# Selective-scan inputs as matrix products into PSUM, in place of elementwise products with a broadcast B

## What was changed

The input of a scan step is now computed by PE. For each unit U is transposed to token-major tiles (UT). For each chunk and state, eight 128x128 diagonal matrices hold B of 128 tokens each (DIAG, 16 x 8 matrices, on DVE for the first chunk and on ACT for the other three). Step m multiplies each of the eight blocks of UT by its diagonal matrix, eight matmuls of 128x128 into one of two PSUM tiles, and the scan reads that tile as float32 from PSUM. The tiles that the y sums and PE's other products had used are rearranged: one tile for the sums (PY, two before) and one for all other products (PW, two before), whose uses stand in one fixed order (JOB). The other products are issued in pieces between the steps, and the projection comes one step later than its scan. BREP and its DMA are gone; CREP stays. `on_pool` is false for every state.

```diff
-        BREP = A.tile("BREP", N * L, BF16)
+        DIAG = A.tile("DIAG", N * L, BF16)
         CREP = A.tile("CREP", N * L, BF16)
         XS = [A.tile("XS0", KT * L, BF16)]
         DT = [A.tile(f"DT{i}", L, BF16) for i in range(2)]
-        U = [A.tile(f"U{i}", L, BF16) for i in range(2)]
+        U = A.tile("U", L, BF16)
+        UT = [A.tile("UT0", L, BF16)]
         DA = [A.tile(f"DA{i}", L, BF16) for i in range(4)]
         M.top = hln_end
         XS.append(M.tile("XS1", KT * L, BF16))
-        DBX = [M.tile(f"DBX{i}", L, BF16) for i in range(3)]
-        H = [M.tile(f"H{i}", L, BF16) for i in range(3)]
+        UT.append(M.tile("UT1", L, BF16))
+        HC = [M.tile(f"HC{i}", L, BF16) for i in range(3)]
+        H = [M.tile(f"H{i}", L, BF16) for i in range(4)]
         SPL = M.tile("SPL", L, F32)
         SPR = M.tile("SPR", L, F32)
         XZB = M.tile("XZB", L + 4, F32)
         XC = M.tile("XC", L, F32)
-        XCT = M.tile("XCT", L, F32)
         ZT = M.tile("ZT", L, BF16)
         WIN = [M.tile(f"WIN{i}", KT * 128, BF16) for i in range(3)]
...
+        LAG = 3
+        PY, PW = P2[2], P2[3]
+        PWB = PS[6][:, :].bitcast(BF16)
+
+        def on_pool(n):
+            return False
...
+            def b_by_token(c):
+                t.wait_ge(w_ev, JOB["bt", c])
+                for b in range(8):
+                    mm = t.transpose(PWB[:, b * 64:(b + 1) * 64], DBC[c % 2][:, b * 128:(b + 1) * 128], EYEB[0:64, 0:64])
+                mm.then_inc(w_mm, 1)
+
+            def u_by_token(u):
+                t.wait_ge(w_ev, JOB["ut", u])
+                t.wait_ge(dt_v, 2 * u + 2)
+                for b in range(8):
+                    mm = t.transpose(PWB[:, b * 128:(b + 1) * 128], U[:, b * 128:(b + 1) * 128], EYEB[:])
+                mm.then_inc(w_mm, 1)
+
+            def inject(m):
+                u, n = divmod(m, N)
+                c, dt = divmod(u, KT)
+                if n == 0:
+                    t.wait_ge(w_ev, JOB["ut", u] + 1)
+                if dt == 0:
+                    if c == 0:
+                        t.wait_ge(dg_v, n + 1)
+                    else:
+                        t.wait_ge(dg_s, N * (c - 1) + n + 1)
+                if m >= 2:
+                    t.wait_ge(sc_v, m - 1)
+                for b in range(8):
+                    o = (n * 8 + b) * 128
+                    mm = t.matmul(P2[m % 2][:, b * 128:(b + 1) * 128], UT[u % 2][:, b * 128:(b + 1) * 128],
+                                  DIAG[:, o:o + 128], start=True, stop=True)
+                mm.then_inc(bx_mm, 1)
...
+            def y_sum(m):
+                u, n = divmod(m, N)
+                if n == 0 and u >= 1:
+                    t.wait_ge(g_v, 2 * u)
+                wait_projected(t, m)
                 for half in range(2):
...
-                    mm = t.matmul(P2[u % 2][:, half * QC:(half + 1) * QC], EYEB[:],
-                                  DBX[m % 3][:, half * QC:(half + 1) * QC], start=(n == 0), stop=(n == N - 1))
+                    mm = t.matmul(PY[:, half * QC:(half + 1) * QC], EYEB[:],
+                                  HC[m % 3][:, half * QC:(half + 1) * QC], start=(n == 0), stop=(n == N - 1))
                 mm.then_inc(y_mm, 1)
...
+            for m in range(NU * N):
+                u, n = divmod(m, N)
+                if m + 1 < NU * N:
+                    inject(m + 1)
+                if n == 1 and u + 1 < NU:
+                    dt_product(u + 1)
+                if 3 <= n <= 6:
+                    part(u, 0, 4 * (n - 3), 4 * (n - 2))
+                if n == 8 and u + 1 < NU:
+                    u_by_token(u + 1)
+                if 9 <= n <= 11:
+                    part(u, 1, (0, 6, 11)[n - 9], (6, 11, 16)[n - 9])
+                if 13 <= n <= 15:
+                    in_product(("z", u), u // KT, (0, 6, 11)[n - 13], (6, 11, 16)[n - 13])
+                if m >= LAG:
+                    y_sum(m - LAG)
+            for m in range(NU * N - LAG, NU * N):
+                y_sum(m)
...
+            def ut_evict(u):
+                s.wait_ge(w_mm, JOB["ut", u] + 1)
+                if u >= 2:
+                    s.wait_ge(bx_mm, N * (u - 1))
+                s.copy(UT[u % 2][:], PWB[:, :]).then_inc(w_ev, 1)
+
+            def diag(c, n):
+                s.wait_ge(w_ev, JOB["bt", c] + 1)
+                s.wait_ge(bx_mm, (8 * c - 1) * N + n + 1)
+                for b in range(8):
+                    o = (n * 8 + b) * 128
+                    d = s.activation(DIAG[:, o:o + 128], EYEB[:], AF.Identity, scale=BTOK[c % 2][:, b * N + n:b * N + n + 1])
+                d.then_inc(dg_s, 1)
...
+                    for k in range(N):
+                        r = 4 + 7 * k // 4
+                        if c < 3 and dt == 7 and r == n:
+                            diag(c + 1, k)
+                        if c >= 1 and dt == 0 and r == 16 + n:
+                            diag(c, k)
+            z_silu(NU - 1)
...
-            def inject(m):
-                u, n = divmod(m, N)
-                c, dt = divmod(u, KT)
-                if n == 0:
-                    v.wait_ge(dt_v, 2 * u + 2)
-                if dt == 0 and n % 4 == 0:
-                    v.wait_ge(bc_in[n // 4], 32 * (c + 1))
-                if m >= 3:
-                    v.wait_ge(y_mm, m - 2)
-                v.tensor_mul(DBX[m % 3][:], U[u % 2][:], BREP[:, n * L:(n + 1) * L]).then_inc(bx_v, 1)
...
+            def diag(n):
+                v.wait_ge(w_ev, JOB["bt", 0] + 1)
+                for b in range(8):
+                    o = (n * 8 + b) * 128
+                    d = v.tensor_scalar(DIAG[:, o:o + 128], EYEB[:], BTOK[0][:, b * N + n:b * N + n + 1], None, ALU.mult)
+                d.then_inc(dg_v, 1)
 
             def scan(m):
                 u, n = divmod(m, N)
                 c, dt = divmod(u, KT)
-                v.wait_ge(bx_v, m + 1)
+                v.wait_ge(bx_mm, m + 1)
                 v.wait_ge(da_ok, m + 1)
+                if m >= 4:
+                    wait_projected(v, m - 4)
+                    c4 = (m - 4) // 128
+                    v.wait_ge(cy_ok, 128 * (c4 // 2) + ((m - 4) % 128 + 1 if c4 % 2 == 0 else 128))
+                k = m % 128
+                v.tensor_tensor_scan(H[m % 4][:], DA[m % 4][:], P2[m % 2][:, :],
+                                     ZEROB[:, 0:1] if c % 2 == 0 else CARRY[:, k:k + 1], ALU.mult, ALU.add).then_inc(sc_v, 1)
+
+            def project(m):
+                u, n = divmod(m, N)
+                c, dt = divmod(u, KT)
+                if dt == 0 and n % 4 == next(k for k in range(4) if not on_pool(4 * (n // 4) + k)):
+                    v.wait_ge(c_in[n // 4], 16 * (c + 1))
+                v.wait_ge(sc_v, m + 1)
                 if m >= 3:
-                    v.wait_ge(hc_v, m - 2)
-                    c3 = (m - 3) // 128
-                    v.wait_ge(cy_ok, 128 * (c3 // 2) + ((m - 3) % 128 + 1 if c3 % 2 == 0 else 128))
-                k = m % 128
-                v.tensor_tensor_scan(H[m % 3][:], DA[m % 4][:], DBX[m % 3][:],
-                                     ZEROB[:, 0:1] if c % 2 == 0 else CARRY[:, k:k + 1], ALU.mult, ALU.add).then_inc(sc_v, 1)
-
-            def project(m):
-                n = m % N
-                v.wait_ge(sc_v, m + 1)
-                v.tensor_mul(DBX[m % 3][:], H[m % 3][:], CREP[:, n * L:(n + 1) * L]).then_inc(hc_v, 1)
+                    v.wait_ge(y_mm, m - 2)
+                v.tensor_mul(HC[m % 3][:], H[m % 4][:], CREP[:, n * L:(n + 1) * L]).then_inc(hc_v, 1)
...
             def gate(u):
                 c, dt = divmod(u, KT)
                 xs = XS[c % 2][:, dt * L:(dt + 1) * L]
                 v.wait_ge(y_mm, N * (u + 1))
-                v.scalar_tensor_tensor(P2[u % 2][:, :], xs, MBC[c // 2][:, 2 * KT + dt:2 * KT + dt + 1], P2[u % 2][:, :],
+                v.scalar_tensor_tensor(PY[:, :], xs, MBC[c // 2][:, 2 * KT + dt:2 * KT + dt + 1], PY[:, :],
                                        ALU.mult, ALU.add).then_inc(g_v, 1)
                 v.wait_ge(g_v, 2 * u + 1)
-                v.wait_ge(z_ok, u + 1)
-                v.tensor_mul(xs, P2[u % 2][:, :], ZT[:]).then_inc(g_v, 1)
...
+            for n in range(4):
+                diag(n)
             for m in range(NU * N):
                 u, n = divmod(m, N)
-                c, dt = divmod(u, KT)
                 scan(m)
-                if m + 1 < NU * N:
-                    inject(m + 1)
-                project(m)
-                if n == 1 and u >= 1:
+                if m >= 1 and not on_pool((m - 1) % N):
+                    project(m - 1)
+                if n == LAG and u >= 1:
                     gate(u - 1)
-                if c < 3 and 1 <= dt <= 4 and n in (5, 11):
-                    conv(c + 1, 2 * (dt - 1) + (0 if n == 5 else 1))
-                if n == 8 and u + 1 < NU:
+                if n == 5 and u + 1 < NU:
                     step_size(u + 1)
-                if c >= 1 and dt == 0 and n in (4, 6, 11, 13):
```

(234 more changed lines are left out.)

156 lines of the change are left out of this document (54 added, 102 removed).

## The program it belongs to

```python
def _mamba(h, Win, Wconv, bconv, Wx, Wdt, bdt, Alog, Dp, Wout):
    x, z = jnp.split(h @ Win, 2, axis=-1)
    xp = jnp.pad(x, ((0, 0), (D_CONV - 1, 0), (0, 0)))
    x = sum((xp[:, k:k + h.shape[1], :] * Wconv[None, None, :, k] for k in range(D_CONV))) + bconv
    x = jax.nn.silu(x)
    dbc = x @ Wx
    dt = jax.nn.softplus(dbc[..., :DT_RANK] @ Wdt + bdt)
    Bm = dbc[..., DT_RANK:DT_RANK + D_STATE]
    Cm = dbc[..., DT_RANK + D_STATE:]
    A = -jnp.exp(Alog)
    dA = jnp.exp(dt[..., None] * A)
    dBx = dt[..., None] * Bm[:, :, None, :] * x[..., None]
    def step(hc, ins):
        dA_t, dBx_t, C_t = ins
        hc = dA_t * hc + dBx_t
        y = jnp.einsum('bdn,bn->bd', hc, C_t)
        return (hc, y)
    ...
    y = (y + Dp * x) * jax.nn.silu(z)
    return y @ Wout
```

## The kernel as it stood

| | |
|---|---|
| time, median of 3 | 4820.34 us (4816.73 to 4920.22) |
| profiled execution, its own time | 4817.04 us |
| its span, slowest core | 4815.1 us |
| DVE busy | 3308.3 us (69%) |
| PE busy, matmuls | 2447.2 us (51%) |
| PE busy, weight loads | 905.4 us (19%) |
| ACT busy | 1785.3 us (37%) |

### One profiled run, no edit

One profiled execution on the slowest core, in us unless ns is written; L12 is line 12 of the kernel. 1 busy time (PEld: TensorE's weight loads), 2 busy tenths in 40 slices (PEclk: granted clock), 3 DMA queues, 4 the chain that ended last, 5 costly groups with the idle time before them and its releaser, 6 DMA issues.

```text
span 4815.1 us, 36527 instructions; the slowest of 8 cores (4792.4 to 4815.1 us)
## 1 busy us (share of the span) xinstructions
PE 2447.2 (51%) x8656; PEld 905.4 (19%) x8656; DVE 3308.3 (69%) x3755; ACT 1785.3 (37%) x2718; POOL 227.0 (5%) x253
## 2 busy tenths in 40 slices
PE   5368766835997881443334443343434333434227
PEld 2023333402443330111101110011101000112113
DVE  0527666565323457599999999989999999333672
ACT  3245555221121115345444444444444443223202
POOL 1000110030000004000000000000000000000000
PEclk9588888957999996666656665666656555655556
DMA  3402443193445654300003000310003000311001
GB/s 83 41 1 18 36 42 33 14 90 86 144 145 113 119 92 148 101 11 12 7 36 90 11 11 4 101 31 11 8 35 88 5 5 5 105 31 35 1 0 70
DMA packets 214111, 242.83 MB, mean 50 GB/s; under 512 B 146737, under 2 KB 146929, under 8 KB 207697
## 3 DMA queue, kind: packets, MB, share of 16 engines
q0 software_dynamic: 144592, 93.03, 14.7%
q1 hardware_dynamic: 69314, 147.48, 9.1%
HBM read 273.88 MB, written 57.16 MB: 69 GB/s over the span
## 4 chain that ended last, share of the span: by engine, by line
DVE 42%; PE 27%; issue 17%; ACT 6%; DMA 5%; DVEq 1%; POOL 0%; ACTq 0%; SPq 0%; POOLq 0%
DVE H L1519 21%; PE PS L564 3%; DVE DBX L1525 2%; PE PS L929 2%; PE PS L916 2%; PE PS L919 2%; DMA W2E<-L_ffn_w 2%; PE PS L1289 2%; DVE XC L1479 2%; DVE YLN L371 2%; PE PS L352 1%; DVE X L1011 1%; PE PS L1658 1%; PE PS L832 1%; PE PS L466 1%
## 5 line engine op out<-in xcount | busy, mean ns | idle before, releaser
L1330 PE MATMUL PS<-DBX,EYEB 128*128 128x512 bf16 x1024 | 461.9, 550 | 1255.9 <-DVE DBX L1525 1255.5
L1411 ACT ACTIVATE DA<-DT,ACOL 128x1024 bf16<-128x1024 bf16 x512 | 580.6, 1146 | 379.0 <-DVE H L1519 376.6
L1519 DVE TENSOR_TENSOR_SCAN H<-DA,ZEROB,DBX 128x1024 bf16<-128x1024 bf16 x256 | 600.1, 2344 | 33.3 <-ACT CARRY L1415 32.6
L1519 DVE TENSOR_TENSOR_SCAN H<-DA,CARRY,DBX 128x1024 bf16<-128x1024 bf16 x256 | 600.2, 2344 | 19.0 <-ACT DA L1411 18.4
L1289 PE MATMUL PS<-HLN,WIN 128*128 128x512 bf16 x1024 | 322.9, 485 | 127.3 <-DMA WXB<-L_attn_m_Wx 99.9
L1330 PEld LDWEIGHTS PS<-DBX,EYEB 128*128 128x128 bf16 x1024 | 72.8, 102 | 1611.2 <-issue 1597.3
L1525 DVE TENSOR_TENSOR DBX<-H,CREP 128x1024 bf16<-128x1024 bf16 x512 | 349.7, 683 | 0.1
L1507 DVE TENSOR_TENSOR DBX<-U,BREP 128x1024 bf16<-128x1024 bf16 x512 | 341.0, 666 | 6.8 <-DMA CREP<-bc_rows 3.6
L564 PE MATMUL PS<-ZLN,WHD 128*128 128x512 bf16 x768 | 198.4, 415 | 3.0 <-ACT ZLN L497 3.0
L1289 PEld LDWEIGHTS PS<-HLN,WIN 128*128 128x128 bf16 x1024 | 123.7, 122 | 336.7 <-issue 282.4
L916 PE MATMUL PS<-YLN,SW1H 128*128 128x512 bf16 x512 | 122.4, 382 | 98.1 <-DVE YLN L371 94.9
(11 more groups left out here) (254 smaller groups left out, 4332.6 us busy)
## 6 DMA issues: line engine op xcount, KB each, us to landing
WIN<-wmsc SPq DMA_DIRECT2D x80, 256.0 KB, 2.7
SW1H<-wfsc SPq DMA_DIRECT2D x64, 256.0 KB, 2.7
SW3H<-wfsc SPq DMA_DIRECT2D x64, 256.0 KB, 3.0
SW2C<-wfsc SPq DMA_DIRECT2D x32, 512.0 KB, 5.2
W1E<-L_ffn_w POOLq DMA_DIRECT2D x8, 2048.0 KB, 25.3
W2E<-L_ffn_w POOLq DMA_DIRECT2D x8, 2048.0 KB, 16.3
BREP<-bc_rows SPq DMA_DIRECT2D x16, 1024.0 KB, 5.9
CREP<-bc_rows SPq DMA_DIRECT2D x16, 1024.0 KB, 8.0
```

The lines of the kernel that those rows point to most:

```text
L1330: mm = t.matmul(P2[u % 2][:, half * QC:(half + 1) * QC], EYEB[:], DBX[m % 3][:, half * QC:(half + 1) * QC], start=(n == 0), stop=(n == N - 1))
L1411: s.activation(DA[m % 4][:], DT[u % 2][:], AF.Exp, scale=ACOL[c // 2][:, dt * N + n:dt * N + n + 1]).then_inc(da_ok, 1)
L1519: v.tensor_tensor_scan(H[m % 3][:], DA[m % 4][:], DBX[m % 3][:], ZEROB[:, 0:1] if c % 2 == 0 else CARRY[:, k:k + 1], ALU.mult, ALU.add).th ...
```

## On the chip

Faster: a run takes 7.5% less time than it did.

The time fell. The ratio of the changed kernel to the kernel before is 0.9247 with a 95% interval of 0.914 to 0.9355; three executions of the changed kernel gave 4469.72, 4470.25 and 4482.16 us, against 4816.73 and 4820.34 us before. A third of the kernel before, 4877.79 us, is in the ratio too and makes its interval wide; without it the ratio is 0.929. (The ratio leaves out executions in which one die ran at a lower clock than the other.) The profiled executions agree: on core 0 the span went from 4815.1 to 4466.5 us, 348.6 us less.

A forecast was written before the change was run, and what follows sets the result against it. The prediction took DVE to bound the scan stage and summed 341 - 20 - 8 - 25 + 15 = 303 us saved, giving 4517 us, 8 in 10 between 4445 and 4640 us.

The forecast's parts named there:

- The product off DVE, 341 us: Scan stage: taking the 0.666 us input product off DVE in 512 steps saves 341 us, all on the critical path.
- The diagonals, 20 us, and the longer chain before the first step, 8 us: First chunk: 128 small DVE products cost some 20 us; transposes and first diagonals before the first step about 8 us.
- The scan from PSUM as fast as from SBUF: DVE's scan, now reading float32 from PSUM, was expected to stay near 2344 ns.
- 25 us for PE's fuller queue and ACT's diagonals: Scan stage: 25 us charged for steps carrying pieces of other PE products and for ACT building later diagonals.
- The eight matmuls, priced near 1.2 us at the low clock: PE, each scan step: eight small matmuls take near 1.2 us if they stream, against a DVE step of 3.03 us.
- The forecast's rival: Each small matmul holds PE 303 ns, a step costs PE 4.0 us, time about 4,980 us; slower by over 2%: 0.05.
- 15 us given back by shorter stalls at chunk borders: Scan stage, borders between chunks: shorter stalls were expected to give back about 15 us.

## Looking back

### Why the prediction was right, and which terms were mis-sized

The main cause of the outcome: DVE bounds the scan stage (before, it was busy 517 of 535 us in one stretch of it), and the change takes one of three DVE instructions out of each of 512 steps. With that product put back on DVE (its rows of B staged by DMA again, the transposes and diagonals left out), and all the rest of the new order kept, the stage from first to last scan took 2038.0 us in place of 1745.5 us. The 292.5 us are five sixths of the 349.8 us that the stage lost. The other 57 us are the new order of PE's and ACT's remaining work and the buffers that go with it, which need no product on PE. The other half of the test, the product on PE with the old order of the rest, was not run. The forecast of 4517 us, 303 us less, had the direction and the main mechanism right, and the time lies in its range of 4445 to 4640 us; term by term:

- *The product off DVE, 341 us.* It gave 311 us, counting what the projection had cost more beside it. The step was summed from durations, 2344 + 666 + 683 = 3.69 us, but the starts of two scans lay 3.45 us apart, and 2.84 us after the change: 0.61 x 512 = 312 us. The Trainium skill, "Perfetto Trace Analysis", section Optimizing Scalar/DVE Operations, says that the write-acknowledgement half of the per-instruction overhead in a profiled duration overlaps with the next instruction; the trace agrees, with records that reach 0.08 us into the next one.
- *The diagonals, 20 us, and the longer chain before the first step, 8 us.* The 128 small products were busy 21.9 us; 96 of them, made between scans, took 15.6 us of DVE's time, and the first 32 stand before the first scan. From the end of the last convolution before the scan stage to the first scan it took 22.07 us before and 23.18 us after, 1.1 us more: 5.3 us of first diagonals stand where DVE had waited 3.6 us for the staged rows of B and C. So 28 us were forecast and 17 us paid.
- *The scan from PSUM as fast as from SBUF.* It held: 2340 ns with a float32 operand in PSUM, 2344 ns with bf16 in SBUF. The same section of the Trainium skill gives DVE about 125 ns of access overhead on PSUM against about 60 ns on SBUF; no such difference shows in this scan, and the measurement decides.
- *25 us for PE's fuller queue and ACT's diagonals.* Almost nothing was paid: DVE waited 0.4 us in front of scans for PE, 2.2 us at projections and 0.4 us for decays. The eight matmuls, priced near 1.2 us at the low clock, took 1.01 us there. The forecast's rival, in which each small matmul holds PE for 303 ns, the mean record of 128-column matmuls elsewhere in the kernel, is refuted: records of 262 ns on average stand eight in 0.61 us at the high clock and eight in 1.01 us at the low one. With every input product made twice, the stage grew by 20.3 us only. The pieces are part of why so little was paid: with PE's other products issued whole, DVE waited 33.5 us at its projections and the stage grew by 34.0 us.
- *15 us given back by shorter stalls at chunk borders.* This step failed in size, and half in place. 51.8 us of idle time went. Of the 51.0 us that DVE had waited for ACT in front of scans, 27.6 us lay in the first units of chunks and the rest in later units of a chunk, nearly all where the next chunk is prepared. Before, ACT ran ahead and then stood in front of evictions and SiLUs of products that PE had not begun, and so came late with the carries and decays that the next scans need. With only ACT's evictions and SiLU moved later in the kernel before, the products still on DVE, the stage lost 47.1 us of its 2095.3 us. PE's higher clock is not the reason, for the clock in that run stayed at 0.63.

On core 0 the time fell by 348.6 us, some 46 us more than forecast: 30 us too much were counted for the product, against 11 us and 25 us too much for the costs (the few us of new waits are in the 51.8 us already), 37 us too little for the waits, and 2.4 us that the scans gave. So the sum is nearer than its terms, because an error of 30 us offset part of 75 us the other way; that much of the agreement is luck. The whole new order gave 10 us more than ACT's order alone; 9 of them are idle time of DVE (14.1 us with the whole order, 22.9 us with ACT's order alone), most of it waits for ACT that the smaller edit had left.

### What to carry to other kernels

Price an instruction of a saturated engine by the distance between starts in the timeline, not by its duration; over 512 steps the difference was 30 us. On an engine that issues in order, put an eviction behind the point at which its producer can have finished: a helper engine that has run ahead and then blocks loses its lead, and the bound engine pays for it (47 us here for four moved calls). In this kernel the work moved to PE, an engine of low share, fitted between two steps of the bound engine, and it could be doubled for 20 us; where it can block a buffer that the bound engine waits for, issue it in pieces (34 us).

### What the runs showed of the hardware that had not been expected

- In these runs the granted clock of PE was higher where PE had more to do, and that paid for part of the added work. In the scan stage (2200 to 3600 us) it was 0.63 before, 0.75 with the input products on PE and 0.90 with each made twice. With PE's other products in one piece, the same work as at 0.75 in a stage 2% longer, it was 0.72. These are means over its two levels, 1.2 and 2.4 GHz. The unchanged y sums took 550 ns a matmul before, 478 ns after and 416 ns in the doubled run. Making every input product twice raised PE's busy time in that stretch only from 867 to 936 us.
- A scan instruction on DVE did not get slower when one operand became float32 in PSUM (2340 against 2344 ns for 128x1,024 elements).
- Projections, unchanged as instructions, took 0.61 us of DVE's time each beside the input product and 0.58 us without it.
